# Bias lines stored twice and token tiles read in four transfers, with a separate one-hot table and a new order of pieces

**Profile.** The page is one execution under the profiler, slowest core; times in us unless marked ns, Lnnn a source line. Parts: engine busy times, 40 slices in busy tenths (PEclk is TensorE's granted clock), DMA queues, the critical chain, the costliest instruction groups (busy, mean ns, idle before and its releaser), DMA issues.

```text
span 127.0 us, 2256 instructions; the slowest of 8 cores (121.7 to 127.0 us)
## 1 busy us (share of the span) xinstructions
PE 104.8 (83%) x791; PEld 68.2 (54%) x795; DVE 78.8 (62%) x203; ACT 65.6 (52%) x147; POOL 41.0 (32%) x63
## 2 busy tenths in 40 slices
PE   5459967549999968999999977858997947999990
PEld 2059754423576536554444435636555736888770
DVE  0434584027592647767898896749934876358972
ACT  4002185901590678354799956355666013999600
POOL 8802100000000020159747902000696030588350
PEclk9999999855999999999999999995599999999999
DMA  3999415999991000000000000000089400000004
GB/s 91 220 358 304 139 7 152 136 262 258 363 350 48 0 0 0 0 0 8 0 0 0 0 0 3 3 5 0 16 167 154 81 0 0 5 0 0 0 0 165
DMA packets 9070, 10.46 MB, mean 82 GB/s; under 512 B 6428, under 2 KB 7364, under 8 KB 8676
## 3 DMA queue, kind: packets, MB, share of 16 engines
q1 hardware_dynamic: 8868, 10.09, 30.8%
q10 hardware_dynamic: 192, 0.24, 0.5%
HBM read 8.47 MB, written 0.55 MB: 71 GB/s over the span
## 4 chain that ended last, share of the span: by engine, by line
PE 54%; DVE 13%; DMA 11%; ACT 9%; issue 6%; POOL 2%; SPq 2%; DVEq 0%; POOLq 0%
PE ps L1061 25%; DMA bmax<-bias_lines 6%; DMA vfb_s<-vfb 4%; PE ps L1202 4%; PE ps L1232 3%; PE ps L1245 3%; PE ps L1118 3%; PE ps L1196 2%; ACT prob L689 2%; DVE st L892 2%; DVE mx L862 2%; DVE x L889 2%; PE ps L1312 2%; DVE rl L1018 2%; PE ps L1164 2%
## 5 line engine op out<-in xcount | busy, mean ns | idle before, releaser
L459 POOL TENSOR_TENSOR rstd<-ve,neghalf 128x2 f32<-128x2 f32 x8 | 5.6, 696 | 54.4 <-DVE ve L832 54.4
L862 DVE TENSOR_REDUCE mx<-ps 128x8 bf16<-128x512 f32 x16 | 9.9, 682 | 5.1 <-PE ps L1153 2.8
L584 ACT ACTIVATE prob<-ps 128x512 f32<-128x512 f32 x16 | 8.3, 602 | 7.9 <-PE ps L1215 7.9
L1061 PE MATMUL ps<-ewh,xh 128*128 128x512 f16 x32 | 12.1, 379 | 0.0
L1061 PE MATMUL ps<-ewh,xl 128*128 128x512 f16 x32 | 12.1, 379 | 0.0
L1061 PE MATMUL ps<-ewl,xh 128*128 128x512 f16 x32 | 12.1, 379 | 0.0
L522 POOL TENSOR_TENSOR ew_s<-prob 128x512 f32<-128x512 f32 x7 | 8.4, 1211 | 5.7 <-ACT prob L689 5.6
L1018 DVE TENSOR_TENSOR rl<-ew_s,rh 128x512 f16<-128x512 f32 x8 | 7.8, 1000 | 3.5 <-POOL ew_s L522 3.4
L1118 PE MATMUL ps<-con_s,xn 128*128 128x128 f32 x32 | 5.6, 299 | 2.9 <-DVE xn L839 2.9
L1367 PE MATMUL ps<-xh,tfc 128*128 128x256 f16 x32 | 7.9, 273 | 0.0
L1368 PE MATMUL ps<-xl,tfc 128*128 128x256 f16 x32 | 7.9, 273 | 0.0
(11 more groups left out here) (185 smaller groups left out, 256.0 us busy)
## 6 DMA issues: line engine op xcount, KB each, us to landing
ew_s<-ew SPq DMA_DIRECT2D x1, 2048.0 KB, 11.3
wvo_s<-wvo SPq DMA_DIRECT2D x2, 512.0 KB, 12.6
wp_s<-wp SPq DMA_DIRECT2D x1, 1024.0 KB, 11.8
wfc_s<-wfc SPq DMA_DIRECT2D x1, 1024.0 KB, 13.6
bst<-bias_lines SPq DMA_DIRECT2D x2, 320.0 KB, 10.6
x<-x SPq DMA_DIRECT2D x2, 256.0 KB, 4.3
wkq_s<-wkq SPq DMA_DIRECT2D x1, 512.0 KB, 5.4
out<-x SPq DMA_DIRECT2D x4, 128.0 KB, 1.8
```

The lines of the kernel that those rows point to most:

```text
L584: act.activation(prob[l][:].rearrange("p (m r) t -> p m r t", m=KT)[:, :, r, cols(c)], psum(f"s{l}", c, r)[:].rearrange("p (m t) -> p m t" ...
L862: dve.tensor_reduce(dst, src, X, ALU.max).then_inc(emptied(f"m{l}", c, r)[0], 1)
L1061: last = pe.matmul(dst, lhsT, rhs, start=n == 0, stop=n == len(terms) - 1)
```

**Old kernel.**

| what | value |
|---|---|
| time, median of 3 | 128.25 us |
| time of the profiled execution | 128.82 us |
| its span, slowest core | 127.0 us |
| spans of the 8 cores | 121.7 to 127.0 us |
| TensorE matmuls busy | 104.8 us (83%) |
| VectorE, ScalarE, GpSimd busy | 78.8, 65.6, 41.0 us |
| chain that ended last | PE 54%, DVE 13%, DMA 11%, ACT 9% |

**Computes.**

```python
buckets = _relative_position_bucket_bidirectional(mem - ctx)      # 512 tokens x 64 context rows
bias = jnp.transpose(rel_bias[buckets], (2, 0, 1))[None]          # 32 buckets, 16 heads
scores = jnp.einsum('bhtd,bhsd->bhts', q, k) + bias
attn = jnp.einsum('bhts,bhsd->bhtd', softmax(scores), v)
...
x = x + _L0_xattn_ref(_layernorm(x), ctx, wq, wk, wv, wo, rel_bias)
x = x + _L0_ffn_ref(_layernorm(x), router_w, router_b, expert_w, expert_b)      # best of 8 experts, gated
x = x + _L1_xattn_ref(_layernorm(x), ctx, ctx, Wq, bq, Wk, bk, Wv, bv, Wo, bo)
x = x + _L1_ffn_ref(_layernorm(x), fast_b, w_fc, w_proj, u, v, gate)            # ternary weights, squared relu
```

**Modification.** The one-hot table gets its own transfer and tile. The fp32 lines are stored twice, the second copy one line (32 bytes) further, with two lines of padding, and the token tiles are read in four transfers of every other partition, so that each partition's source begins at an even line; before, each half was read in one transfer with 32 bytes between the starts of two partitions. The pieces of all five engines, the banks and the fills are in a new order.

```diff
 PROGRAMS = {
     "sp": """
-        lx/0 lc/0 ls/0 lk0/0 lq0/0 lx/1 le/0 bl/0 lk1/0 bm/0 lv0/0 bt/0 lr/0 lb/0 lp/0 lf/0 lv1/0 tf/0 tg/0 tu/0
+        ls/0 lx/0 lx/1 lc/0 lq0/0 lk0/0 le/0 bl/0 lv0/0 bm/0 bt/0 lk1/0 lp/0 lr/0 lb/0 lf/0 lv1/0 tw/0 tu/0 tx/0
...
     "act": """
-        x0/0 bl/0 q0/0 x0/1 es/0 k0/0 q0/1 t0/0 z0a/0 z0b/0 et/0 w0/0 t0/1 d0/0 v0/0 we0/0 we1/0 we2/0 z0b/1
+        bl/0 x0/0 q0/0 x0/1 es/0 et/0 t0/0 q0/1 k0/0 z0b/0 z0a/0 w0/0 d0/0 t0/1 we0/0 we1/0 v0/0 we2/0 z0a/1
...
     "dve": """
-        n0a/0 k0/0 sa/0 n0b/0 n0a/1 ka0/0 n0b/1 q0/0 bl/0 m0/0 q0/1 ka1/0 m0/1 a0/0 va0/0 d0/0 g0/0 f0/0 r0/0
+        k0/0 sa/0 n0a/0 n0b/0 bl/0 n0a/1 n0b/1 ka0/0 q0/0 m0/0 q0/1 a0/0 m0/1 g0/0 d0/0 va0/0 f0/0 r0/0 we0/0
...
     "pe": """
-        sa/0 bl/0 x0/0 ka0/0 q0/0 x0/1 m0/0 q0/1 t0/0 s0/0 z0/0 ka1/0 m0/1 w0/0 va0/0 t0/1 d0/0 g0/0 v0/0 f0/0
-        r0/0 s0/1 z0/1 o0/0 w0/1 d0/1 x1/0 v0/1 r0/1 g/0 ea0/0 o0/1 eb1/0 eb0/0 ea1/0 x1/1 h/0 eb2/0 eb0/1 b/0
+        sa/0 bl/0 x0/0 ka0/0 x0/1 q0/0 m0/0 q0/1 t0/0 s0/0 z0/0 m0/1 w0/0 t0/1 g0/0 va0/0 d0/0 f0/0 r0/0 v0/0
+        s0/1 z0/1 o0/0 w0/1 v0/1 d0/1 x1/0 ka1/0 r0/1 g/0 ea0/0 o0/1 eb0/0 eb1/0 ea1/0 ea2/0 x1/1 eb2/0 h/0 g/1
...
-FILL = {("sa", 0): 7, ("x0", 0): 1, ("t0", 0): 2, ("q0", 1): 2, ("w0", 1): 2, ("x2", 1): 1, ("r1", 1): 1, ("sr", 0): 1}
+FILL = {
+    ("sa", 0): 2, ("x0", 0): 4, ("q0", 0): 1, ("m0", 0): 1, ("q0", 1): 1, ("s0", 0): 1, ("va0", 0): 1,
+    ("w0", 0): 1, ("f0", 0): 1, ("t0", 1): 1, ("x2", 0): 1, ("x2", 1): 3, ("x3", 0): 3,
+}
...
-        ld32 = nc.dram_tensor("bias_lines32", (2, NL, NP), F32, kind="Internal").ap()
+        ld32 = nc.dram_tensor("bias_lines32", (2, 2, NL + 2, NP), F32, kind="Internal").ap()
...
             def lines_out(c):
                 sp.wait_ge(*emptied("bl", c))
                 sp.dma_start(ld16.rearrange("(a p) h -> p a h", p=JL), lines16[:]).then_inc(lines_stored, 16)
                 for half in range(2):
-                    sp.dma_start(ld32[half].rearrange("(a p) n -> p a n", p=JL), lines32[:, :, half]).then_inc(lines_stored, 16)
+                    for odd in range(2):
+                        sp.dma_start(ld32[half, odd, odd:odd + NL].rearrange("(a p) n -> p a n", p=JL),
+                                     lines32[:, :, half]).then_inc(lines_stored, 16)
...
-                sp.wait_ge(lines_stored, 48)
+                sp.wait_ge(lines_stored, 80)
                 for half in range(2):
-                    src = bass.AP(ld32.tensor, half * NL * NP, [[NP, S], [1, TB * NP]])
-                    sp.dma_start(bst[half * S:(half + 1) * S].rearrange("p t n -> p (t n)"), src).then_inc(bst_loaded, 16)
+                    for odd in range(2):
+                        at = (half * 2 + odd) * (NL + 2) + 2 * odd
+                        src = bass.AP(ld32.tensor, at * NP, [[2 * NP, S // 2], [1, TB * NP]])
+                        sp.dma_start(bst[half * S + odd:(half + 1) * S:2].rearrange("p t n -> p (t n)"), src).then_inc(bst_loaded, 16)
...
             act.dma_start(rel_s[:], rel).then_inc(ld_rel, 16)
-            act.dma_start(con_s[:], con).then_inc(ld_con, 16)
+            act.dma_start(onehot[:], con[0:NB, 0:NL]).then_inc(ld_oh, 16)
+            act.dma_start(con_s[:], con[:, NL:CW]).then_inc(ld_con, 16)
...
             def bias_lines(c):
                 free("bl", c)
-                pe.wait_ge(ld_con, 16)
+                pe.wait_ge(ld_oh, 16)
                 pe.wait_ge(ld_rel, 16)
```

More of the change, by code:

```diff
@@ L60, in constants @@
     rows = np.arange(P)
+    oh = np.zeros((P, NL))
+    oh[bucket(S - 1 - np.arange(NL)), np.arange(NL)] = 1
+    c["onehot"] = oh
     c["ident"] = np.eye(P)
@@ L68, in constants @@
     c["dsum"] = ones.reshape(P, -1)
-    oh = np.zeros((P, NL))
-    oh[bucket(S - 1 - np.arange(NL)), np.arange(NL)] = 1
-    c["onehot"] = oh
     c["first"] = np.tile(np.arange(E, 0, -1)[None, :], (P, 1))
@@ L92 @@
 for _text in """
[L93 to L97, removed]
+    bl 3 | ea0 2 5 | eb0 4 3 | ea1 2 4 | eb1 0 5 | c1 0 5 | c3 2 7 | c0 3 0 | c2 6 1 | pa 0 1 | pb 4 3 | x0 7 1
+    q0 5 5 | t0 0 6 | s0 4617 6105 | w0 3 0 | d0 0 4 | v0 5 6 | x1 3 5 | h 3 5 | x2 5 6 | q1 7 1 | t1 6 4
+    s1 1325 7603 | w1 2 0 | d1 4 0 | v1 7 7 | x3 5 3 | l 6 3 | sa 5 | ka0 0 | m0 4710 0125 | va0 7 | g0 2 | f0 3
+    r0 7 5 | o0 37 35 | ka1 1 | g 0 7 | b 6 1 | ea2 1 4 | eb2 0 0 | ea3 7 7 | eb3 6 6 | g1 3 | m1 2345 0476 | va1 0
+    f1 0 | r1 4 7 | o1 32 73 | sr 4
 """.replace("\n", "|").split("|"):
@@ L102 @@
             HOMES[_name, _c] = [int(digit) for digit in _digits]
-FILL = {("sa", 0): 7, ("x0", 0): 1, ("t0", 0): 2, ("q0", 1): 2, ("w0", 1): 2, ("x2", 1): 1, ("r1", 1): 1, ("sr", 0): 1}
+FILL = {
+    ("sa", 0): 2, ("x0", 0): 4, ("q0", 0): 1, ("m0", 0): 1, ("q0", 1): 1, ("s0", 0): 1, ("va0", 0): 1,
+    ("w0", 0): 1, ("f0", 0): 1, ("t0", 1): 1, ("x2", 0): 1, ("x2", 1): 3, ("x3", 0): 3,
+}
 PROGRAMS = {
     "sp": """
-        lx/0 lc/0 ls/0 lk0/0 lq0/0 lx/1 le/0 bl/0 lk1/0 bm/0 lv0/0 bt/0 lr/0 lb/0 lp/0 lf/0 lv1/0 tf/0 tg/0 tu/0
-        tw/0 tx/0 ya/0 yb/0 ya/1 yb/1
+        ls/0 lx/0 lx/1 lc/0 lq0/0 lk0/0 le/0 bl/0 lv0/0 bm/0 bt/0 lk1/0 lp/0 lr/0 lb/0 lf/0 lv1/0 tw/0 tu/0 tx/0
+        tf/0 tg/0 ya/0 yb/0 ya/1 yb/1
@@ L112 @@
     """,
     "pool": """
-        n0a/0 n0a/1 kb0/0 n1a/0 n1a/1 e0/0 kb1/0 e1/0 e0/1 e1/1 n2b/0 n2a/0 n2a/1 ub/0 n2b/1 n3a/0 n3a/1 c2/0
-        c0/0 c1/0 c3/0 c0/1 c2/1 c1/1 yb/0 ya/0
+        n0a/0 n0a/1 kb0/0 n1a/0 n1a/1 kb1/0 e0/0 e1/0 e0/1 e1/1 n2b/0 n2a/0 n2a/1 ub/0 n2b/1 n3a/0 n3a/1 c0/0
+        c1/0 c3/0 c2/0 c1/1 c0/1 c2/1 ya/0 yb/0
     """,
     "act": """
-        x0/0 bl/0 q0/0 x0/1 es/0 k0/0 q0/1 t0/0 z0a/0 z0b/0 et/0 w0/0 t0/1 d0/0 v0/0 we0/0 we1/0 we2/0 z0b/1
-        z0a/1 w0/1 we3/0 x1/0 d0/1 v0/1 sf0/0 g/0 sf1/0 e0/0 x1/1 h/0 e1/0 g/1 sf2/0 sf3/0 e0/1 sp/0 e1/1 h/1
@@ L120 @@
-        tg/0 tf/0 tx/0 x2/0 tw/0 q1/0 x2/1 q1/1 t1/0 z1a/0 z1b/0 t1/1 z1a/1 z1b/1 v1/0 w1/0 w1/1 d1/0 d1/1 v1/1
-        x3/0 l/0 x3/1 c2/0 c0/0 l/1 c1/0 c3/0 c0/1 c2/1 c1/1 c3/1
+        bl/0 x0/0 q0/0 x0/1 es/0 et/0 t0/0 q0/1 k0/0 z0b/0 z0a/0 w0/0 d0/0 t0/1 we0/0 we1/0 v0/0 we2/0 z0a/1
+        z0b/1 w0/1 v0/1 x1/0 d0/1 sp/0 g/0 tx/0 e0/0 e1/0 x1/1 we3/0 h/0 sf0/0 g/1 sf1/0 sf2/0 sf3/0 e0/1 e1/1
+        h/1 tw/0 tf/0 x2/0 q1/0 x2/1 tg/0 q1/1 t1/0 z1b/0 z1a/0 t1/1 z1a/1 w1/0 z1b/1 d1/0 v1/0 w1/1 v1/1 d1/1
@@ L122 @@
+        x3/0 l/0 c0/0 x3/1 c1/0 l/1 c3/0 c2/0 c1/1 c0/1 c2/1 c3/1
     """,
     "dve": """
-        n0a/0 k0/0 sa/0 n0b/0 n0a/1 ka0/0 n0b/1 q0/0 bl/0 m0/0 q0/1 ka1/0 m0/1 a0/0 va0/0 d0/0 g0/0 f0/0 r0/0
-        we0/0 we1/0 o0/0 n1a/0 n1b/0 d0/1 x1/0 r0/1 g/0 o0/1 n1a/1 n1b/1 we2/0 x1/1 we3/0 g/1 b/0 e2/0 sf/0 sp/0
-        e3/0 n2a/0 b/1 e2/1 a1/0 n2b/0 e3/1 n2a/1 n2b/1 g1/0 m1/0 va1/0 m1/1 f1/0 tf/0 tg/0 tx/0 tw/0 d1/0 d1/1
-        r1/0 r1/1 o1/0 n3a/0 o1/1 n3b/0 n3a/1 x3/0 n3b/1 l/0 x3/1 sr/0 c2/0 l/1 c0/0 c1/0 c3/0 c0/1 c2/1 c1/1
+        k0/0 sa/0 n0a/0 n0b/0 bl/0 n0a/1 n0b/1 ka0/0 q0/0 m0/0 q0/1 a0/0 m0/1 g0/0 d0/0 va0/0 f0/0 r0/0 we0/0
@@ L128 @@
+        we1/0 o0/0 n1a/0 n1b/0 d0/1 we2/0 x1/0 r0/1 ka1/0 sp/0 g/0 o0/1 n1a/1 n1b/1 x1/1 g/1 we3/0 b/0 e2/0 sf/0
+        a1/0 e3/0 n2a/0 b/1 n2b/0 e2/1 e3/1 n2a/1 n2b/1 va1/0 m1/0 g1/0 tx/0 m1/1 f1/0 tf/0 tw/0 tg/0 d1/0 r1/0
+        d1/1 o1/0 n3a/0 r1/1 n3b/0 x3/0 o1/1 l/0 n3a/1 n3b/1 x3/1 c1/0 l/1 c0/0 sr/0 c3/0 c2/0 c1/1 c0/1 c2/1
         c3/1 yb/0 ya/0 ya/1 yb/1
@@ L130 @@
     "pe": """
-        sa/0 bl/0 x0/0 ka0/0 q0/0 x0/1 m0/0 q0/1 t0/0 s0/0 z0/0 ka1/0 m0/1 w0/0 va0/0 t0/1 d0/0 g0/0 v0/0 f0/0
-        r0/0 s0/1 z0/1 o0/0 w0/1 d0/1 x1/0 v0/1 r0/1 g/0 ea0/0 o0/1 eb1/0 eb0/0 ea1/0 x1/1 h/0 eb2/0 eb0/1 b/0
-        g/1 ea0/1 ea2/0 ea1/1 ea3/0 eb1/1 eb3/0 h/1 ea2/1 b/1 eb2/1 ea3/1 eb3/1 x2/0 q1/0 g1/0 x2/1 m1/0 q1/1
-        va1/0 t1/0 m1/1 s1/0 z1/0 f1/0 t1/1 s1/1 z1/1 v1/0 w1/0 w1/1 d1/0 v1/1 d1/1 r1/0 r1/1 o1/0 o1/1 x3/0
-        sr/0 l/0 x3/1 c2/0 c0/0 l/1 c1/0 c3/0 c0/1 c2/1 c1/1 c3/1 pa/0 pb/0 yb/0 pa/1 ya/0 ya/1 pb/1 yb/1
+        sa/0 bl/0 x0/0 ka0/0 x0/1 q0/0 m0/0 q0/1 t0/0 s0/0 z0/0 m0/1 w0/0 t0/1 g0/0 va0/0 d0/0 f0/0 r0/0 v0/0
+        s0/1 z0/1 o0/0 w0/1 v0/1 d0/1 x1/0 ka1/0 r0/1 g/0 ea0/0 o0/1 eb0/0 eb1/0 ea1/0 ea2/0 x1/1 eb2/0 h/0 g/1
+        ea0/1 eb0/1 ea1/1 b/0 eb1/1 ea3/0 eb3/0 h/1 eb2/1 b/1 ea2/1 ea3/1 eb3/1 x2/0 va1/0 q1/0 x2/1 m1/0 q1/1
+        g1/0 t1/0 m1/1 s1/0 z1/0 f1/0 t1/1 s1/1 z1/1 w1/0 v1/0 d1/0 w1/1 r1/0 v1/1 d1/1 o1/0 sr/0 r1/1 x3/0 o1/1
+        l/0 c0/0 c1/0 x3/1 c3/0 l/1 c2/0 c1/1 c0/1 c2/1 c3/1 pb/0 pa/0 yb/0 ya/0 pa/1 ya/1 pb/1 yb/1
     """,
@@ L221, in xattn_ffn @@
         bank = [es.enter_context(nc.psum_tensor(f"ps{n}", [P, 512], F32)) for n in range(NBANKS)]
-        con_s = sb("con_s", [P, CW])
-        c_s = {k: con_s[:, at:at + n] for k, (at, n) in CONSTS.items()}
+        con_s, onehot = sb("con_s", [P, CW - NL]), sb("onehot", [NB, NL])
+        c_s = {k: con_s[:, at - NL:at - NL + n] for k, (at, n) in CONSTS.items() if k != "onehot"}
         ident = c_s["ident"]
@@ L323, in emptied @@
```

(8 more changed lines are left out.)

**Effect.** Change in run time: +2.5%.

The time went from 128.25 us (128.1 to 128.42, 4 runs) to 132.66 us (131.05 to 133.56, 4 runs). The ratio is 1.025, 95% interval 1.019 to 1.031: the change makes the kernel slower by about 3.2 us. The profiled execution took 131.05 us, against 128.82 us before. Executions well above the fastest of the same kernel, or with one die much slower than the other, are in the medians of this document but not in its ratios, so the ratios are what to compare where one is given.

The account below looks back on a forecast made before the run. Where the change acts, TensorE was taken as bound by arrivals, waiting for bmax, not by its own work. 128.25 us, less 4.3 us reaching the second half's scores, plus 0.5 us for reordered pieces, gave about 124.4 us (121.0 to 127.4).

Parts of the forecast that it names:

- the bias lines get ready 6 us earlier: Layer 0, VectorE: the copy of the bias lines moves from 16.54 us to near 10.3 us, some 6 us earlier.
- TensorE is full from there on: From the second half's scores in layer 0 to the experts' end, TensorE is nearly full, so most of the gain is carried.
- 0.5 us for the rest: After the second half's scores: reordered pieces later lose perhaps 0.5 us of the gain.
- bmax is there near 22.5 us, 5 us earlier: Layer 0 maxima, second half: with the old 7.9 us from asking to use, bmax comes 5 us earlier, no longer last.
- Half a microsecond was allowed for queueing behind the expert weights: Bias path to bmax: queueing behind the expert weights may take back half a microsecond of the earlier copy.
- from 21.58 to about 22.2 us: Layer 0, ScalarE: both expert sums, 2.1 us each, ahead of the transposed maxima delay the first exponentials; 0.7 us taken off.
- About 4.3 us reach the scores of the second half: Layer 0: of the 5 us at bmax about 4.3 us reach these scores; bst comes in time near 28 us.
- Aligned sources of the token tiles should only relax a transfer that is not waited for: Token tile reads: aligned sources only relax a transfer not waited for; no gain counted in the sum.
- The cost of two more stores: Bias path to bmax: two more stores of 0.48 us each take back 1 us.
- the rival of the prediction: Reordered tail, later x and four bst reads colliding with wvo outweigh the bias path: near 129 us; chance of slower 0.11.

**Why the prediction was wrong.**

The prediction forecast 124.4 us (121.0 to 127.4); the kernel took 132.66 us, 1.025 of the time before (1.019 to 1.031). bmax is the bias tile of the row maxima, bst that of the scores, and a dip is a stretch in which the granted clock of TensorE is at 0.5. It said: the bias lines get ready 6 us earlier, so bmax lands 5 us earlier, so 4.3 us are won up to the scores of the second half of layer 0, and TensorE is full from there on, so that the gain is carried to the end. What came instead: 0.8 us lost up to those scores (medians of the cores), 0.6 us lost behind them without a dip, and about 1.8 us lost by the clock.

- **The main cause of the slowdown: the granted clock in the attention of layer 1, which the prediction did not price.** The prediction took TensorE as full behind the first half and put 0.5 us for the rest, though the page before has a dip at 86 to 92 us. In the changed kernel the clock of five of eight cores is at 0.5, the 1.2 GHz level, for 3 to 10 us between 84 and 96 us. Those cores take 127.8 to 129.0 us, the three others 124.1 to 125.4 us. With thirteen matmuls on zeros put ahead of three pieces of that attention, and nothing else changed, the clock stays at 1.00 there on all cores, the spans are 124.4 to 126.3 us and the ratio to the kernel before falls from 1.025 to 1.003. The old kernel dips late as well, but loses 1.1 to 1.6 us by it where the new one loses 1.5 to 3.6 us; twelve such matmuls took 0.8% off it. Of the 3.2 us about 1.8 us go to the clock and about 1.4 us are left with both kernels filled; this split is an estimate from ratios with intervals of 0.4 to 0.6% each. The Trainium skill, "TensorE: Matmul & The Clock Gate", HAM oscillation, warns that gaps in TensorE's work let its clock be halved, so that the following matmuls start slow. This case's trace agrees: on the changed kernel's slowest core TensorE was busy 1.84 of 3 us at 81 to 84 us, the clock fell at 85 us, and the two groups of score matmuls that followed took 1.96 and 2.09 us, where at 1.00 they take 1.15 us.
- **Why the clock falls on more cores and for longer than before is shown in part.** The new banks make the second half's scores wait 0.84 us for the last exponential of the first half. With one bank moved that wait was gone, and cores without a late dip gained 0.9 us, more than the 0.6 us by which the new second half was behind the old one. The clock was low on 43 of 88 core spans instead of 21 of 32, and the ratio was 1.011. So the wait is part of the reason and not all of it. Cores of one execution with the same list and nearly the same busy time (1.84 and 1.93 of 3 us at 81 to 84 us) differ in whether the clock falls; why is open.
- **"bmax is there near 22.5 us, 5 us earlier": the mechanism was right, the size wrong, and it was no longer the limit.** The lines were copied at 9.62 us, 6.9 us earlier. (The prediction's own terms, 6.2 us less 1.5 us, give 4.7 us and not 5.) Half a microsecond was allowed for queueing behind the expert weights; issued while those weights were still landing, the stores took 5.7 us to land instead of 1.6 us, so bmax was asked for only 2.3 us earlier. It then landed quickly (2.6 us) and was not waited for.
- **The expert sums move the first exponentials "from 21.58 to about 22.2 us": mis-sized.** They started at 23.84 us. The prediction counted the expert sums on ScalarE, but not that the transposes of the other half now stand ahead of the first queries on TensorE: the queries' matmuls start at 13.62 us instead of 12.53 us, and ScalarE's copy of them at 17.22 us instead of 15.30 us, which is 1.9 of the 2.3 us. The exponentials, not bmax, now released the row maxima of the second half, at 24.87 us. That is 2.6 us earlier on the slowest core, but only 1.0 us earlier in the median of the cores (24.6 us against 25.6 us): the prediction read its wait for bmax off the slowest core.
- **"About 4.3 us reach the scores of the second half": this step failed outright.** They came 0.8 us later in the median (first read of bst at 35.45 us against 34.65 us). The scores need the PSUM bank of the weighted values, as they did before, but ScalarE now copies those values out only after two expert copies; TensorE waited 1.77 us for it. With that copy put first, the scores' bias was read at 33.7 us (median), 1.7 us sooner, as a wait for the bank would have it. So this wait, 1.7 us, ate the 1.0 us won at bmax and more.
- **"Aligned sources of the token tiles should only relax a transfer that is not waited for": this held.** With the lines stored once and read in two transfers in the new order, the tiles took 6.7 us to land instead of 4.3 us and the time stayed the same, 132.03 us. The cost of two more stores was put at 1 us. In the new order they put off the asking for bmax by 0.3 us, and nothing waits for it; in the old order, where bmax is waited for, the two stores and the four reads alone made the kernel 1.3% slower (0.6 to 2.1%).
- **That the reordered tail, the later x and the reads of bst cost more than the bias path gives was the rival of the prediction**, near 129 us. The direction came true, but its reasons mostly did not: the bias tiles were in time, and cores without a late dip lost only 0.6 us behind the first read of bst.

**What to carry to other kernels.**

When the metric is the slowest of eight cores, read the view of all cores first: if spans fall into two groups by granted clock, put filler matmuls into the waits of the stretch where it drops before judging a schedule. A large gain on one path is worth only the distance to the next one, so follow each engine's list up to the next common point, and include PSUM banks: an early piece that must wait for a bank released by a late copy gives the gain back. Small stores issued behind a large load landed only about when it did (5.7 us instead of 1.6 us), so producing them earlier doesn't land them equally earlier. Read such a wait on all cores: the slowest one had 2.6 us to win at bmax, the median one 1.0 us.

**What the runs showed of the hardware.**

- The same program in the same execution had cores 5 us apart, mostly by whether the clock fell in one stretch: from bst to the last matmul 86.7 us without a dip, 88.3 to 90.3 us with one. Thirteen matmuls on zeros (six in a row took 1.46 us) kept the clock up there on all eight cores of that execution, and on 79 of 80 core spans of ten.
- A dip costs by its length and its place. Late dips of some 3.4 us cost 1.1 to 1.4 us before the change and 1.5 us after it, those of 6 to 7 us 1.6 us before and 2.0 to 2.8 us after, and those of 10 us, which only the changed kernel has, 3.5 to 3.6 us. That a dip of one length costs more after the change may be due to the new waits beside it; this isn't shown. A dip at 26 to 29 us, between bmax and bst, cost 1.5 us (12.2 us against 10.7 us). One at 35 to 40 us, behind the first read of bst, cost nothing that shows: with the fills, cores with and without it took the same 86.7 us from there to the last matmul.
- Reading 64 rows that overlap and start 32 bytes apart took 6.7 us in two transfers of 320 KB; the same bytes from starts 64 bytes apart, in four transfers of 160 KB, took 4.3 us each (medians from issue to landing), in the same order of transfers. Alignment and splitting were changed together, so which of them helps stays open.
